# Reordering one step of VectorE in a linear-attention block: the heads' norms ahead of the second head's weights

**Profile.** The page is one execution under the profiler, slowest core; times in us unless marked ns, Lnnn a source line. Parts: engine busy times, 40 slices in busy tenths (PEclk is TensorE's granted clock), DMA queues, the critical chain, the costliest instruction groups (busy, mean ns, idle before and its releaser), DMA issues.

```text
span 1189.5 us, 38226 instructions
## 1 busy us (share of the span) xinstructions
PE 1103.7 (93%) x15106; PEld 825.0 (69%) x15106; DVE 911.7 (77%) x2198; ACT 729.6 (61%) x1341; POOL 476.7 (40%) x493
## 2 busy tenths in 40 slices
PE   4799999999999999999999999999999999999996
PEld 3576767767677776767767677677767767677764
DVE  6777778787787877778777777777778787787774
ACT  3566666666666666666666666666666666666663
POOL 5433433433434433434433434433433433434342
PEclk9999999999999999999999999999999999999999
DMA  3011211112121121212112121121212112121121
GB/s 117 15 37 22 49 28 44 28 29 48 24 50 26 25 53 22 49 28 47 24 29 49 22 55 22 22 55 22 49 27 49 23 29 49 22 46 22 23 46 23
DMA packets 137392, 43.12 MB, mean 36 GB/s; under 512 B 110592, under 2 KB 136832, under 8 KB 137216
## 3 DMA queue, kind: packets, MB, share of 16 engines
q1 hardware_dynamic: 137216, 40.68, 15.7%
HBM read 11.08 MB, written 4.19 MB: 13 GB/s over the span
## 4 chain that ended last, share of the span: by engine, by line
PE 76%; DVE 18%; issue 3%; ACT 3%; POOL 0%; DMA 0%; POOLq 0%; ACTq 0%
PE b_s L510 8%; PE b_n L493 8%; PE b_n L477 6%; PE b_oT L542 6%; PE b_s L535 5%; PE b_x L432 5%; PE b_y L432 5%; PE b_x L434 5%; PE b_x L433 5%; DVE o L936 3%; PE b_s L528 3%; PE b_y L434 2%; PE b_y L433 2%; DVE k_lo L958 2%; PE b_q L432 2%
## 5 line engine op out<-in xcount | busy, mean ns | idle before, releaser
L364 POOL TENSOR_TENSOR w_lo<-weights,w_hi 128x512 f16<-128x512 f32 x256 | 297.6, 1163 | 594.5 <-ACT w_hi L746 594.5
L921 DVE SCALAR_TENSOR_TENSOR weights<-b_s,causal 128x512 f32<-128x512 f32 x256 | 176.0, 688 | 87.9 <-PE b_s L510 87.5
L746 ACT ACTIVATE w_hi<-weights 128x512 f16<-128x512 f32 x256 | 160.4, 627 | 131.9 <-DVE weights L921 131.6
L715 ACT ACTIVATE q_sq<-b_q 128x512 f32<-128x512 f32 x128 | 76.5, 598 | 175.9 <-PE b_q L434 175.9
L493 PE MATMUL b_n<-v_hi,k_tok 128*64 128x198 f16 (+2 forms) x1536 | 91.2, 224 | 34.1 <-DVE norm_sq L948 33.9
L936 DVE TENSOR_TENSOR o<-b_s,rden 128x256 f32<-128x256 f32 x256 | 108.7, 425 | 8.8
L953 DVE SCALAR_TENSOR_TENSOR q_lo<-b_q,norm_inv,q_hi 128x512 f16<-128x512 f32 x128 | 95.1, 743 | 18.5 <-ACT q_hi L727 18.5
L535 PE MATMUL b_s<-v_hi,w_hi 128*128 128x66 f16 x1024 | 107.2, 194 | 0.0
L535 PE MATMUL b_s<-v_lo,w_hi 128*128 128x66 f16 x1024 | 106.1, 193 | 0.0
L535 PE MATMUL b_s<-v_hi,w_lo 128*128 128x66 f16 x1024 | 105.4, 193 | 0.0
L493 PEld LDWEIGHTS b_n<-v_hi,k_tok 128*64 128x64 f16 x1536 | 72.7, 108 | 45.2 <-DVE norm_sq L948 44.8
(11 more groups left out here) (175 smaller groups left out, 3313.5 us busy)
## 6 DMA issues: line engine op xcount, KB each, us to landing
x_in<-X SPq DMA_DIRECT2D x16, 256.0 KB, 3.5
x_res<-X SPq DMA_DIRECT2D x16, 256.0 KB, 3.2
out<-out_sb SPq DMA_DIRECT2D x16, 256.0 KB, 2.6
k_tok<-k_hi SPq DMA_TRANSPOSE x128
k_tok<-k_lo SPq DMA_TRANSPOSE x128
vs_rows<-vs_hi SPq DMA_DIRECT2D x96, 1.0 KB
vs_rows<-vs_lo SPq DMA_DIRECT2D x96, 1.0 KB
wv<-WvT SPq DMA_DIRECT2D x1, 512.0 KB, 3.9
```

Source lines behind the costliest of these rows:

```text
L364: pool.tensor_tensor(w_lo[:, h], weights[:, h], w_hi[:, h], ALU.subtract).then_inc(w_lo_ready[h], 1)
L746: act.activation(w_hi[:, h], weights[:, h], ACT.Copy).then_inc(w_hi_ready[h], 1)
L921: dve.scalar_tensor_tensor(out=weights[:, h], in0=b_s[h][:, :].rearrange("p (c q) -> p c q", c=C), scalar=W_SCALE, in1=causal_all, op0=ALU ...
```

**Old kernel.**

| | before |
|---|---|
| median of 3 runs | 1191.82 us |
| time of the profiled execution | 1191.2 us |
| its span | 1189.5 us |
| TensorE matmul busy | 1103.7 us (93%) |
| VectorE busy | 911.7 us (77%) |
| ScalarE busy | 729.6 us (61%) |
| GpSimd busy | 476.7 us (40%) |
| mean granted TensorE clock | 0.998 |
| chain that ended last, by engine | PE 76%, DVE 18%, issue 3%, ACT 3% |
| TensorE idle before the states, until `norm_sq` | 33.9 us, 127 times |

**Computes.**

```python
def _fastmax_causal_p1(q, k, v):
    qn = jnp.max(jnp.linalg.norm(q, axis=-1), axis=-1)[..., None, None]
    kn = jnp.max(jnp.linalg.norm(k, axis=-1), axis=-1)[..., None, None]
    q = LIM * q / qn
    k = LIM * k / kn
    n = q.shape[2]
    kv = jnp.cumsum(k[..., :, None] * v[..., None, :], axis=2)
    num = A0 * jnp.cumsum(v, axis=2) + A1 * jnp.einsum('bhnd,bhnde->bhne', q, kv)
    ksum = jnp.cumsum(k, axis=2)
    den = A0 * jnp.arange(1, n + 1, dtype=q.dtype) + A1 * jnp.einsum('bhnd,bhnd->bhn', q, ksum)
    return num / den[..., None]

xn = _layernorm(x, axis=-1)
s = _L0_attn_ref(xn, Wq, Wk, Wv, Wo, bo)          # heads, _fastmax_causal_p1, @ Wo.T + bo
g = _silu(_L0_ffn_ref(xn, w_gate, w_up, w_down))  # w_down @ (silu(gate) * up)
return x + s * g
```

**Patch.** In VectorE's turn, `norms_of_heads(n)` goes directly behind `reduce_norms(n)`, and `make_weights(u, 1)` behind it. Nothing is added or removed, and the other engines' orders stay.

```diff
                     make_weights(u, 0)
                     if more:
                         reduce_norms(n)
-                    make_weights(u, 1)
                     if more:
                         norms_of_heads(n)
+                    make_weights(u, 1)
                     if not (first and t == 0):
                         outputs_lo(u - 1)
```

**Effect.** The edit cost 6.3% of the run time.

With the changed order the kernel takes 1267.62 us (1266.34 to 1267.69, 4 runs) against 1192.28 us before (1191.37 to 1193.04, 4 runs): 75.3 us more, a ratio of 1.063 with a 95% interval of 1.0611 to 1.0648. The forecast was 1254 us, slower. The profiled execution spans 1266.0 us at a mean granted TensorE clock of 0.996 (0.998 before), and runs at 0.989 and 0.997 took the same time (1267.59 and 1267.64 us), so the clock has next to no part in the difference.

The account below looks back on a forecast made before the run. TensorE (93% busy), closely coupled to VectorE, was taken to bound the kernel. A stop of 0.62 less 0.09, about 0.53 us, in about 127 turns gave 67 us, less some 5 us: 1254 us, range 1230 to 1270 us.

Parts of the forecast that it names:

- That the norms gain nothing: TensorE's wait for norm_sq ahead of the states: held by the spread matmuls, so the move shifts norm_sq by 0.05 us at most.
- Which wait would be new: Between states and output projection: TensorE waits for oT_lo, delayed by the second head's weights, about 0.53 us a turn.
- The slack of oT_lo: Ahead of TensorE's output projection: oT_lo could come about 0.09 us later at no cost, taken off its 0.62 us delay.
- The deduction of 5 us: Some 5 us taken off the 67 us loss for turns where VectorE ran late and the norms come earlier.
- The strongest way to the other side: Where VectorE is late, norm_sq gains up to 0.26 us: 1159 us at best, likelier 1185; chance of over 0.2% faster 0.04.

**Why the prediction was right in direction and mechanism, and 14 us short in size.**

**The main cause.** VectorE's low part of the transposed outputs, oT_lo, for which TensorE's output projection waits, starts 0.62 us later in the median turn, because the second head's weights now stand in front of it. TensorE's idle time in front of that projection went from 2.8 us to 74.5 us, of a loss of 75.3 us, and its other idle time stayed at 83.0 us. With oT_lo put in front of the second head's weights, and the norms left first, the wait was gone and the kernel took 1214.6 us, though the weights were then later still. Of the 22.6 us that were left, 21.8 us stand in the three turns of eight in which a feed-forward product follows the output projection directly and waits for v_lo, VectorE's low part of the values, which came behind the weights. With the order of before and only something else put in front of oT_lo, the turn grew by about oT_lo's delay (0.07 us gave 0.05 us, 0.45 us gave 0.44 us).

**That the norms gain nothing held.** The forecast was that the read of the spread norms is held by TensorE's two spread matmuls, which come behind its value projection, and not by VectorE's order. After the change VectorE stood idle in front of it for 0.69 us, 85.7 us in 127 turns, all of it for those matmuls, and TensorE's wait for it stayed (33.9 us before, 35.2 us after).

**Which wait would be new held.** oT_lo's delay was put at 0.62 us a turn and measured 0.62 us in the median turn; the stop in front of the output projection was the one named. The same delay of the work behind oT_lo, and of ScalarE's second copy and GpSimd's second low part, did not add to it, as forecast: TensorE's idle time at all other places was 83.0 us before and after.

**The slack of oT_lo was the term that missed.** It was put at 0.09 us, from one turn's start of the output projection's first matmul at 654.23, less oT_lo's end at 654.08, less 0.06 us for a signal. It is 0.02 us at most: with a tiny operation on PSUM put in front of it, oT_lo came 0.07 us later and the kernel took 6.3 us more. Two things were wrong with the sum. The signal's 0.06 us was taken from another operation (the read of the norms ends at 653.48, the next weight load starts at 653.54), while from oT_lo's end to the load that it releases the distance is 0.12 us. The size of the operation is not the reason: v_lo, of the same 128x512 elements, released a load 0.05 us after its end in 44 turns of the run with oT_lo put ahead of the weights. What makes the 0.12 us stays open. And the end of the wait was read at the matmul; the load of its weights starts 0.03 us earlier, at 654.20. That the table of waits had only 2 entries for oT_lo before was read as slack, but the matmuls in front of that load are drawn as ending at 654.25, so a wait that ends at 654.20 leaves no gap there and no entry. The load stood 0.80 us behind oT_lo's start before and after alike, though oT_lo had moved by 0.62 us, which says that oT_lo released it both times. At 127 turns the 0.07 us are 9 us.

**The deduction of 5 us was wrong.** It was for turns in which VectorE ran late and the norms would come earlier. No such gain came: after the change the read of the norms waited for the spread matmuls in all 127 turns, and TensorE's wait for it did not get shorter. 67 + 9 us less nothing are 76 us, and 75.3 us were measured.

**The strongest way to the other side did not come.** It gave 1159 to 1185 us and needed the read of the norms (norm_sq) to start earlier, up to 0.26 us a turn, and TensorE's later idle time to absorb oT_lo's delay. Neither happened in any of the eight kinds of turn of a batch; each got longer by 0.60 to 0.62 us in the median.

**What to carry to other kernels.**

Before an operation is moved forward in an engine's order, ask what releases it. Here it was a matmul that another engine had placed late, so the move only put an idle stretch in front of it and 0.6 us of other work behind it, in front of the one result that the critical engine needed next. For slack in front of a matmul, compare the start of its weight load with the start of the operation that may release it, before and after that operation is moved: where the distance stays the same, there was no slack, even if the table of waits shows nothing. One order alone does not say it, because both may follow a third thing at fixed distances, as oT_lo and the states both follow norm_sq here. And when such an order is repaired, the next operation in the queue may be the one that is late, as v_lo, the values' low part, was at a cost of 21.8 us.

**What the runs showed of the hardware that was not expected.**

A VectorE operation with nothing but SBUF operands waited for a running GpSimd operation. In the order of before, a tensor_scalar on 128x4 elements with its input in SBUF was put in front of oT_lo. It took 0.54 us and ended 0.02 to 0.03 us after GpSimd's 1.16 us subtraction (w_lo) in 127 of 128 turns; in the last turn it came before that subtraction began and took 0.16 us. With its input in PSUM, directly in front of oT_lo again, it took 0.15 us in the median turn. An operation on 128x512 elements with two SBUF inputs, put in front of oT_lo likewise, ended 0.54 to 0.55 us after the same subtraction and took 1.06 us in the median turn, where the weights, of the same form but with one input in PSUM, take 0.69 us. GpSimd seems to have waited for it in return: behind it the power of the norms (norm_inv) took 1.14 us in the median, and 0.70 us in the kernels before and after. This is its row in the run with the large operation, with total us and mean ns behind the bar:

```profile
L358 POOL TENSOR_TENSOR norm_inv<-norm_sq,minus_half 128x2 f32<-128x2 f32 x128 | 146.4, 1144 | 5.3 <-DVE norm_sq L949 5.3
```

The Trainium skill states this in SBUF — State Buffer, section "Who interferes with whom": VectorE and GpSimd share one pair of SBUF ports; a tensor_scalar in a 2-port mode contends for it, and so does an operation with two SBUF inputs beside a GpSimd operation that reads SBUF; whoever starts first keeps it for the whole instruction while the other is blocked. These runs agree, with 0.54 us beside w_lo against 0.16 us without it and 0.15 us from PSUM; which mode the tensor_scalar ran in, no trace here shows. The kernel's own operations in that stretch (weights, oT_lo, v_lo) all have one input in PSUM and keep their 0.68 to 0.69 us beside a running GpSimd operation.
